# LoRA's first product from X operands in SBUF, and the sums T3 and T4 of W0 stored by the second pair of samples

### Which function is being tuned?

```python
def l0(x, ids, W0, bias, A, Bw):        # x: (8, 512, 2048), W0: (2048, 2048)
    y = einsum('bsd,od->bso', x, W0) + bias
    h = einsum('bsd,brd->bsr', x, A[ids])            # rank 16
    return y + einsum('bsr,bor->bso', h, Bw[ids])

def l1(x, W1, ids):                                  # W1: (8, 2048, 2048)
    return einsum('bsi,boi->bso', x, W1[ids])

x = x + l0(x, ids_lora, W0, bias, A, Bw)
x = x + l1(x, W1, ids_weight)
```

### What was edited?

The LoRA product no longer has units and loads of its own: 28 units per pair in place of 36. It is done in two halves of 16 matmuls, before units P1,2 and P2,1 for sample s and before Q5,2 and Q4,1 for sample t, from the split X operands that the seven products hold in SBUF. For sample t the operands of Q5 and of Q4 stand in, with A or sums of its halves. The first half is copied from PSUM by ScalarE (`copy_h`) and added to the second by VectorE (`add_h`). P7 and Q4 change places, so that two quarters of the result, Y22 and Y12, are finished after P7; Y11 is finished by VectorE and no longer by ScalarE. T3 and T4 are formed by the first pair and by the second, and stored only by the second.

```diff
-    P1, P2, Q5, P6, Q3, P7, Q4 = range(7)
+    P1, P2, Q5, P6, Q3, Q4, P7 = range(7)
+    FORMED = (Q5, P6, Q3, P7)
     ORDER = ((0, 0), (0, 1), (1, 1), (1, 0))
-    UNITS = 36
-    FIRST = (0, 8, 12, 20, 24, 28, 32)
-    WINDOW = (0, 3, 6, 7)
-    HPOS = (1, 2, 4, 5)
+    UNITS = 28
+    Y11, Y21, Y22, Y12 = range(4)
+    ENDS = (P2, Q3, P7, P7)
...
-        return j * UNITS + FIRST[p] + (WINDOW[q] if p in (P1, Q5) else q)
-
-    def h_unit(sample, g):
-
-        return (sample // 2) * UNITS + FIRST[Q5 if sample % 2 else P1] + HPOS[g]
+        return j * UNITS + 4 * p + q
+
+    def h_before(b, half):
+
+        j = b // 2
+        return (unit(j, Q5, 2), unit(j, Q4, 1))[half] if b % 2 else (unit(j, P1, 2), unit(j, P2, 1))[half]
+
+    def h_product(b, half):
+
+        return 7 * (b // 2) + ((Q5, Q4) if b % 2 else (P1, P2))[half]
+
+    h_at = {h_before(b, half): (b, half) for b in range(NB) for half in range(2)}
...
     def summed(j, p):
 
 
-        return j == 0 and p in (Q5, P6, P7, Q4)
+        return (j == 0 and p in (Q5, P6, Q4, P7)) or (j == 1 and p in (Q4, P7))
+
+    def saved(j, p):
+
+        return (j == 0 and p in (Q5, P6)) or (j == 1 and p in (Q4, P7))
 
     def plus_i(j, p, q):
 
-        return ORDER[q] in ((0, 0), (1, 1)) and (p in (P1, Q3) or (j == 0 and p in (Q5, P6, P7)))
+        return ORDER[q] in ((0, 0), (1, 1)) and (p in (P1, Q3) or (summed(j, p) and p != Q4))
 
     def xa_count(pp):
 
         return 5 * (pp // 7) + (1, 2, 3, None, None, 4, 5)[pp % 7]
 
-    def part_step(j, p):
-
-        return unit(j, p, 3) + (9 if p == P2 or (p == Q4 and j < NP - 1) else 5)
+    def part_step(j, quarter):
+
+        if j == NP - 1:
+            return unit(j, ENDS[quarter], 3) + (5, 5, 4, 6)[quarter]
+        return unit(j, ENDS[quarter], 3) + (5, 5, 5, 9)[quarter]
...
-                if n in h_at:
-                    b, g = h_at[n]
-                    load_raw(place_of["w", n], x_units[b, g])
-                    return
                 j, p, q = at[n]
                 c, g = ORDER[q]
                 v = 2 * c + g
                 a11, a12, a21, a22 = quarter(0, 0, c, g), quarter(0, 1, c, g), quarter(1, 0, c, g), quarter(1, 1, c, g)
-                if j > 0:
-                    if j == 1 and p in (Q5, P6, P7, Q4):
-                        wait_saved(sp, unit(0, p, q))
-                    load_raw(place_of["w", n], (a11, a12, w0_made[0, v], w0_made[1, v], a22, w0_made[2, v],
-                                                w0_made[3, v])[p])
-                    return
-                if p in (P6, Q4):
-                    wait_saved(sp, unit(0, Q5 if p == P6 else P6, q))
-                load_raw(place_of["w", n], (a11, a12, a11, w0_made[0, v], a22, a21, w0_made[1, v])[p])
                 if summed(j, p):
-                    load_raw(place_of["+", n], (None, None, a21, a22, None, a22, a12)[p])
+                    if j == 0 and p in (P6, Q4):
+                        wait_saved(sp, unit(0, Q5 if p == P6 else P6, q))
+                    load_raw(place_of["w", n], (None, None, a11, w0_made[0, v], None, w0_made[1, v], a21)[p])
+                    load_raw(place_of["+", n], (None, None, a21, a22, None, a12, a22)[p])
+                else:
+                    if j > 0 and saved(j - 1, p):
+                        wait_saved(sp, unit(j - 1, p, q))
+                    load_raw(place_of["w", n], (a11, a12, w0_made[0, v], w0_made[1, v], a22, w0_made[3, v],
+                                                w0_made[2, v])[p])
...
-            def hi_a(b, g):
-                hu = 4 * b + g
+            def hi_a(b, half):
+
                 act.wait_ge(a_loaded, 16 * (b + 1))
-                if hu >= 2:
-                    act.wait_ge(w_used, h_unit((hu - 2) // 4, (hu - 2) % 4) + 1)
-                nc.scalar.copy(a_rep[hu % 2][:, :, :, 0:RANK],
-                               a_in[:, g * UK:(g + 1) * UK, :].unsqueeze(2).broadcast_to([P, UK, REP, RANK])
-                               ).then_inc(a_hi_done, 1)
+                if b % 2 and half:
+                    act.wait_ge(a_summed, b // 2 + 1)
+                if 2 * b + half >= 1:
+                    act.wait_ge(h_half_summed, 2 * b + half)
+                for g in range(2):
+                    k = (0 if b % 2 else 2 * half) + g
+                    nc.scalar.copy(a_rep[g][:, :, :, 0:RANK],
+                                   a_in[:, k * UK:(k + 1) * UK, :].unsqueeze(2).broadcast_to([P, UK, REP, RANK])
+                                   ).then_inc(a_hi_done, 1)
+
+            def copy_h(b):
+
+                act.wait_ge(h_half_summed, 2 * b + 1)
+                if b >= 2:
+                    act.wait_ge(w_used, b_last(8 * (b // 2 - 1) + (7 if b % 2 else 3)) + 1)
+                nc.scalar.copy(h_half[b % 2], h_ps).then_inc(h_half_copied, 1)
...
-            def take_y11(j, c):
-
-                if j == 0 and c == 0:
-                    act.wait_ge(bias_loaded, 16)
-                if j > 0:
-                    act.wait_ge(y22_stored, 64 * j)
-                for m in range(4):
-                    if m < 2:
-                        act.wait_ge(two_summed, 14 * j + 2 * P2 + c + 1)
-                    else:
-                        act.wait_ge(w_used, unit(j, P2, 2 * c + 1) + 1)
-                    k = 4 * c + m
-                    nc.scalar.activation(rows_of(u, c, m), in_halves(ps[2 * c + m // 2][:, m % 2:m % 2 + 1, :]),
-                                         ACT.Identity, bias=bias[:, k:k + 1]).then_inc(y11_made, 1)
...
-            def lo_a(b, g):
-                hu = 4 * b + g
-                dve.wait_ge(a_hi_done, hu + 1)
-                nc.vector.tensor_tensor(a_rep[hu % 2][:, :, :, RANK:2 * RANK],
-                                        a_in[:, g * UK:(g + 1) * UK, :].unsqueeze(2).broadcast_to([P, UK, REP, RANK]),
-                                        a_rep[hu % 2][:, :, :, 0:RANK].bitcast(F32), ALU.subtract).then_inc(a_lo_done, 1)
+            def lo_a(b, half):
+                if b % 2 and half:
+                    dve.wait_ge(a_lo_done, 4 * b + 2)
+                    nc.vector.tensor_tensor(a_in[:, 0:2 * UK, :], a_in[:, 0:2 * UK, :], a_in[:, 2 * UK:4 * UK, :], ALU.add
+                                            ).then_inc(a_summed, 1)
+                for g in range(2):
+                    k = (0 if b % 2 else 2 * half) + g
+                    dve.wait_ge(a_hi_done, 4 * b + 2 * half + g + 1)
+                    nc.vector.tensor_tensor(a_rep[g][:, :, :, RANK:2 * RANK],
+                                            a_in[:, k * UK:(k + 1) * UK, :].unsqueeze(2).broadcast_to([P, UK, REP, RANK]),
+                                            a_rep[g][:, :, :, 0:RANK].bitcast(F32), ALU.subtract).then_inc(a_lo_done, 1)
+
+            def add_h(b):
+                dve.wait_ge(h_half_summed, 2 * b + 2)
+                dve.wait_ge(h_half_copied, b + 1)
+                nc.vector.tensor_tensor(h_ps, h_ps, h_half[b % 2], ALU.add).then_inc(h_added, 1)
...
             def take_y(j, p, c):
 
+
+                if p == P2 and j > 0 and c == 0:
+                    dve.wait_ge(y22_stored, 64 * j)
                 for m in range(4):
                     wait_two(j, p, c, m // 2)
                     k = 4 * c + m
                     bank = in_halves(ps[2 * c + m // 2][:, m % 2:m % 2 + 1, :])
-                    if p == Q3:
+                    if p == P2:
+                        dve.wait_ge(t1_copied, 4 * j + 2 * c + m // 2 + 1)
+                        nc.vector.scalar_tensor_tensor(rows_of(u, c, m), bank, bias[:, k:k + 1], rows_of(t1, c, m),
+                                                       ALU.add, ALU.add).then_inc(y11_made, 1)
+                    elif p == Q3:
                         nc.vector.scalar_tensor_tensor(rows_of(t1, c, m), bank, bias[:, 8 + k:9 + k], rows_of(t1, c, m),
                                                        ALU.add, ALU.subtract).then_inc(y21_made, 1)
-                    elif p == P7:
+                    elif p == Q4:
                         if m == 0:
                             dve.wait_ge(v5_less_u, 2 * j + c + 1)
+                        nc.vector.scalar_tensor_tensor(rows_of(v5, c, m), bank, bias[:, k:k + 1], rows_of(v5, c, m),
+                                                       ALU.add, ALU.add).then_inc(v5_plus_q4, 1)
+                    else:
                         nc.vector.scalar_tensor_tensor(rows_of(u, c, m), rows_of(u, c, m), bias[:, 8 + k:9 + k], bank,
                                                        ALU.add, ALU.subtract).then_inc(y22_made, 1)
-                    else:
-                        nc.vector.scalar_tensor_tensor(rows_of(v5, c, m), bank, bias[:, k:k + 1], rows_of(v5, c, m),
-                                                       ALU.add, ALU.add).then_inc(y12_made, 1)
-
-            def part_y(j, p):
-
-                tile, kept, parted = {P2: (u, y11_kept, y11_parted), Q3: (t1, y21_kept, y21_parted),
```

(119 more changed lines are left out.)

91 lines of the change are left out of this document (46 added, 45 removed).

### What did one profiled run look like?

The page is one execution under the profiler, slowest core; times in us unless marked ns, Lnnn a source line. Parts: engine busy times, 40 slices in busy tenths (PEclk is TensorE's granted clock), DMA queues, the critical chain, the costliest instruction groups (busy, mean ns, idle before and its releaser), DMA issues.

```text
span 2607.4 us, 26771 instructions
## 1 busy us (share of the span) xinstructions
PE 2541.3 (97%) x11136; PEld 2096.0 (80%) x11136; DVE 1684.7 (65%) x942; ACT 1044.9 (40%) x687; POOL 139.6 (5%) x117
## 2 busy tenths in 40 slices
PE   8989989999999999999999999999999999999999
PEld 6767867788878888788888888888888888888887
DVE  5457565465654665555657777767767776776774
ACT  5313134422244322443224354454535445454542
POOL 0000000000000000000000100101010000101000
PEclk9999999999999999999999999999999999999999
DMA  8587896557765566655577886959678595967854
GB/s 315 194 296 287 298 356 265 205 197 250 245 238 195 209 231 238 234 203 219 205 251 258 259 289 182 350 162 299 233 225 292 179 351 164 290 238 224 297 174 133
DMA packets 138875, 634.13 MB, mean 243 GB/s; under 512 B 13956, under 2 KB 31492, under 8 KB 82692
## 3 DMA queue, kind: packets, MB, share of 16 engines
q1 hardware_dynamic: 112624, 571.58, 59.9%
q0 software_dynamic: 23680, 44.05, 9.6%
q10 hardware_dynamic: 2452, 16.79, 1.6%
HBM read 523.31 MB, written 109.05 MB: 243 GB/s over the span
## 4 chain that ended last, share of the span: by engine, by line
PE 85%; DMA 7%; DVE 3%; ACT 3%; issue 1%; SPq 1%; POOL 0%; ACTq 0%; DVEq 0%; POOLq 0%
PE ps L1257 15%; PE ps L1259 15%; PE ps L1260 15%; PE ps L1165 13%; PE ps L1167 13%; PE ps L1166 13%; DMA raw<-in_base_units 2%; ACT w_hi L698 2%; DMA w_made<-raw 1%; DMA raw<-in_x_units 1%; DMA k_raw<-in_weight_units 1%; PE ps L1175 1%; DVE w_lo L891 1%; DMA b_in<-in_lora_b_rows 1%; DVE xa L910 1%
## 5 line engine op out<-in xcount | busy, mean ns | idle before, releaser
L1165 PE MATMUL ps<-x_hi,w_hi 128*128 128x512 f32 x1776 | 696.4, 392 | 51.2 <-DVE x_lo L915 20.9
L1257 PE MATMUL ps<-w_hi,yc_hi 128*128 128x512 f32 x1792 | 697.3, 389 | 0.5 <-DVE c L1083 0.5
L1260 PE MATMUL ps<-w_hi,yc_lo 128*128 128x512 f32 x1792 | 697.1, 389 | 0.0
L1259 PE MATMUL ps<-w_lo,yc_hi 128*128 128x512 f32 x1792 | 697.1, 389 | 0.0
L1166 PE MATMUL ps<-x_lo,w_hi 128*128 128x512 f32 x1776 | 694.2, 391 | 0.0
L1167 PE MATMUL ps<-x_hi,w_lo 128*128 128x512 f32 x1776 | 694.0, 391 | 0.0
L891 DVE TENSOR_TENSOR w_lo<-raw,w_hi 128x2048 fp32r<-128x2048 f32 x143 | 328.6, 2302 | 333.6 <-ACT w_hi L698 333.0
L698 ACT CAST w_hi<-raw 128x2048 fp32r<-128x2048 f32 x143 | 272.5, 1911 | 526.6 <-PE ps L1167 297.0
L1165 PEld LDWEIGHTS ps<-x_hi,w_hi 128*128 128x128 f32 x1776 | 335.4, 189 | 128.5 <-ACT w_hi L698 40.8
L1257 PEld LDWEIGHTS ps<-w_hi,yc_hi 128*128 128x128 f32 x1792 | 336.3, 188 | 71.1 <-issue 1.2
L1259 PEld LDWEIGHTS ps<-w_lo,yc_hi 128*128 128x128 f32 x1792 | 336.3, 188 | 69.8
(11 more groups left out here) (72 smaller groups left out, 1414.8 us busy)
## 6 DMA issues: line engine op xcount, KB each, us to landing
k_raw<-in_weight_units SPq DMA_DIRECT2D x76, 1024.0 KB, 7.4
raw<-in_base_units SPq DMA_DIRECT2D x71, 1024.0 KB, 6.4
raw<-in_x_units SPq DMA_DIRECT2D x64, 1024.0 KB, 6.5
raw<-w_made SPq DMA_DIRECT2D x56, 1024.0 KB, 6.1
y_in<-y_parts SPq DMA_DIRECT2D x112, 512.0 KB, 6.7
raw<-in_weight_units SPq DMA_DIRECT2D x52, 1024.0 KB, 7.4
xa<-in_x_units SPq DMA_DIRECT2D x39, 1024.0 KB, 7.1
T<-in_weight_units SPq DMA_DIRECT2D x32, 1024.0 KB, 10.9
```

Source lines behind the costliest of these rows:

```text
L1165: nc.tensor.matmul(bank, wh[:, r, o], xh[:, r, :], start=first, stop=False, skip_group_check=True)
L1257: nc.tensor.matmul(bank, yh[:, k, s], kh[:, r, :], start=(starts and r == 0), stop=False, skip_group_check=True)
L1259: nc.tensor.matmul(bank, yh[:, k, s], kl[:, r, :], start=False, stop=False, skip_group_check=True)
L1260: mm = nc.tensor.matmul(bank, yl[:, k, s], kh[:, r, :], start=False, stop=(stops and r == UK - 1), skip_group_check=True)
```

### How fast was the old version?

| | before |
|---|---|
| median of 3 executions (lowest to highest) | 2610.51 us (2609.57 to 2612.61) |
| the profiled execution | 2609.1 us, span 2607.4 us |
| TensorE (PE) matmul busy | 2541.3 us, 97%, 11136 matmuls |
| VectorE (DVE) busy | 1684.7 us, 65%, 942 instructions |
| ScalarE (ACT) busy | 1044.9 us, 40%, 687 instructions |
| moved to and from HBM | 523.31 MB read, 109.05 MB written, 243 GB/s |
| loads of X through `raw` | 64 of 1 MB |
| loads of W0 through `raw`, of stored sums | 71 and 56 of 1 MB |
| TensorE idle before L1165, by releaser | 51.2 us: VectorE `x_lo` L915 20.9, ScalarE `w_hi` L698 19.8, issue 5.6 |

### What was expected?

The prediction took TensorE to bound the kernel, its 11136 matmuls costing about 2523 us. Its terms: 2610.5 - 4 - 17 - 13 - 6 + 10, about 2580 us, range 2560 to 2600 us.

### What happened to the run time?

The edit hardly moved the run time (+0.17%).

| | before | after |
|---|---|---|
| median (lowest to highest) | 2611.12 us (2609.04 to 2615.1, 20 runs) | 2615.32 us (2612.06 to 2619.13, 20 runs) |
| ratio of after to before | | 1.0017, 95% interval 1.001 to 1.0023 |
| span of the profiled execution | 2607.4 us | 2612.6 us |

The change made the kernel slower by 0.17%. The forecast was 2580 us, 2560 to 2600 us.

The account below looks back on a forecast made before the run.

Parts of the forecast that it names:

- TensorE bounds the kernel, the matmul count stays, and only idle time and lowered clock can be won: Whole kernel: 11136 matmuls cost about 2523 us; winnable are about 61 us of idle time and some 15 us of lowered clock.
- 4 us at the start and 17 us where the first pair forms T1 and T2: First pair: four loads, casts and subtractions per unit go, winning 4 us at the start, 12 us idle, 5 us clock.
- 13 us from the cast waits of the later pairs: Later pairs: TensorE's 14.8 us of waits for the cast of W operands mostly go, 13 us won.
- The wait of 11.3 us for an X operand: Placed at the second pair's start after stores of T3 and T4; may move to the third pair; half counted, 6 us.
- 0.6 us for each of 8 samples for the new chain from the second LoRA half to its use: After LoRA's second half: about 3.3 us of addition, cast and subtractions against 12 matmuls of 2.7 us; 5 us cost.
- 5 us where the layers meet: Meeting of the layers: two quarters are now finished together on VectorE, a cost of about 5 us.
- Clock: First pair, where T1 and T2 are formed: 5 us of lowered clock won, part of the 17 us there.
- The strongest way to the other side: 10 us lost at each pair's end, 15 us stall from second pair's stores: 2620 us; chance of slower 0.06.

### Why was the prediction wrong?

The main cause: taking LoRA's first product off the load path gains time, and two things in the same change cost more than it gains. Giving the weight sums T3 and T4 to the second pair of samples cost that pair 20.7 us: it took 348.1 us, and 327.4 us with only the sums put back to the first pair, which in turn grew by 8.6 us. Ending two quarters of the result together with the last product made a Y operand of the second layer late: the 740 matmuls from the meeting of the layers took 187.3 us (167.9 us before), and 172.8 us with only that operand loaded ahead of the stores of Y12, a quarter of the result. With both undone the kernel took 2586.37 us, 0.93% under the kernel before, with the LoRA part and the new order of products untouched: some 24 us of gain, and 28.9 us lost again in the two places.

The prediction added up 30 us of gain; the two profiled executions differ by 5.2 us of loss. Cut at equal counts of matmuls, and with each matmul taken at its undisturbed 226.6 ns, the parts are: the first pair up to its fifth product -20.3 us, its rest +1.9 us; the second pair -5.0 us from its LoRA stages and +20.7 us from its sums; the third and fourth pair -10.1 us; the meeting of the layers +19.4 us; the start and the rest of the second layer -1.5 us.

Point by point:

- *TensorE bounds the kernel, the matmul count stays, and only idle time and lowered clock can be won.* Right. 11136 matmuls in both, and the undisturbed third and fourth pair of the changed kernel run at 227.4 ns per matmul. But 15 us of lowered clock to be won was too much: by the granted clock and the starts of matmuls, 9.0 us were lost to it before (under *Clock* below).
- *4 us at the start and 17 us where the first pair forms T1 and T2.* Right. Up to the first matmul of Q3, the first pair's fifth product, 226.6 us passed for 840 matmuls before and 202.6 us for 824 after (16 of LoRA's come later now). At 226.6 ns each that leaves 36.2 us of idle time and lowered clock before and 15.9 us after: 20.3 us won, where 21 us were forecast.
- *13 us from the cast waits of the later pairs.* Right in itself: 5.0 us in each of the third and fourth pair and in the second once its sums are gone, 15 us. The waits for ScalarE's casts had been 1.0 and 1.8 us at each LoRA stage, and none is left.
- *The wait of 11.3 us for an X operand, at the start of the second pair behind the stores of T3 and T4; it may move to the third pair with the stores, half is counted as won.* This is the step that failed, and in the reading of the trace first. The wait ended at 349.7 us, and the first pair ends at 386 us:

```profile
349.74 0.77 PE L1165 MATMUL ps<-x_hi,w_hi 128*128 128x512 f32 x1 [11.29 <-DVE x_lo L915]
```

  It was in the first pair's last product, Q4 in the old order, one that loads and adds two weight blocks per unit, and was most of the 13.5 us lost there. The chain that ended in it goes back through the two transfers into `b_in`, 8.8 us for the load and 8.7 us for the accumulating one. So it was a price of the product in which sums are formed, not of what came after, and the change has both pairs form these sums. From Q3 on, the first pair lost 15.6 us before; it still loses 17.5 us (waits of 3.6 and 8.9 us in Q4 and the clock behind them) with none of these sums stored. The second pair loses 20.7 us more than with the sums ready. Where 6 us of gain stood, 22.6 us of loss (1.9 + 20.7) came. The forecast gave the second pair's own sums no price at all. With the sums back in the first pair, that pair loses 22.2 and 24.3 us from Q3 on (with and without the Y operand moved), 6.6 and 8.7 us more than before the change: here the new form is worse than the old, and whether by the LoRA chain or by the order of Q4 and P7 stays open.
- *0.6 us for each of 8 samples for the new chain from the second LoRA half to its use.* The mechanism was right, the size too high: 0.9 us for the four samples of the undisturbed pairs, 0.2 us each. In the pairs with sums the same place is where the lateness shows, 8.9 and 12.6 us, but it isn't its cause: with the LoRA result moved ahead in VectorE's order these waits were gone, waits of 5.8 and 8.8 us for X operands came some 40 us later, and the kernel was 4.2 us faster in all.
- *5 us where the layers meet.* The term was mis-sized: 19.4 us. The part that was meant, VectorE's extra work, is the first wait of 3.1 us, which ends with a weight operand that VectorE split behind four sums of Y22. With only the Y operand loaded early, 4.9 us were left of the 19.4 us, which is what was forecast. The larger part was not thought of: SyncE issues in order, and the load of the third Y operand stood behind the four stores of Y12, which now is made last. It was issued 34.3 us after the second layer's first matmul and took 18.9 us (23.3 and 12.7 us before). ScalarE stood 22.9 us with it, and TensorE 12.1 us for a PSUM copy behind it in ScalarE's program.
- *Clock.* The prediction counted 5 us won where the first pair forms T1 and T2. There it came out: matmuls ran at 1.2 GHz for 13.8 us before and 4.5 us after, and half of that is lost. Nothing was put down for the clock elsewhere, and it fell again behind the waits in Q4 of the first and the second pair and at the meeting of the layers. Over the whole kernel the granted clock is 0.5, which is 1.2 GHz, for 30.7 us before and 61.4 us after. TensorE was idle in 12.8 and 28.6 us of these, which costs nothing more; matmuls ran in the other 17.9 and 32.8 us, and half is lost: 9.0 us before, 16.4 us after, 7.4 us more. The chain of the kernel after shows it behind the wait at Q4:

```profile
287.81 0.14 issue
287.95 0.77 PE ps L1218
288.71 0.43 PE ps L1208
289.14 0.43 PE ps L1209
289.56 0.43 PE ps L1210
```

0.43 us from matmul to matmul, where 0.23 us is the rule. The Trainium skill, "TensorE: Matmul & The Clock Gate", section "What's actually happening", gives these two levels, the lower one for an idle TensorE, and says that activity releases the throttle. The trace agrees: in the kernel after, each of the seven stretches at 1.2 GHz began within a wait of TensorE and ended while matmuls ran.

The strongest way to the other side named these very places, the crowding where two quarters end last and the stores in the second pair, at 2620 us. It was given too little weight: the chance of slower was 0.06. (Its terms don't give 2620 us: 15 us and 10 us at three or four ends of pairs, added to 2580 us, are 2625 us or more.) Its reason was half right. The sums cost by their doubled loads and additions more than by their stores: the first pair lost 17.5 us from Q4 on with no sum stored there, and with the eight stores put there the pair took 8.6 us more.

### What carries over to other kernels?

Before moving work that a trace shows next to a stall, place the stall: convert its time into the product or stage it stands in (count matmuls), since the price goes with the stage and is paid in every pair that gets it. Where engines and the load queue all work in order, moving one result forward or one load back moved the wait to the next operand (3.6 and 3.0 us of 20.7 us won); taking the doubled loads out of the stage, with the additions and stores that belong to them, won all of it. When the last result of a stage is made later, follow what stands behind its stores in the issuing queue.

### What did the runs show of the hardware?

- What the lowered clock cost behind a wait did not grow with the wait. The clock fell while TensorE still waited, so part of each stretch at 1.2 GHz lay in idle time. Behind the waits of 8.9, 12.6 and 12.1 us of the kernel after, matmuls ran at 1.2 GHz for 4.3, 4.5 and 5.1 us; behind those of 3.6, 3.2 and 3.1 us, for 5.2, 6.1 and 3.1 us. Half of each is lost, 1.5 to 3.0 us. A short wait is thus the dearer one for its length. Not every short one was followed by a lower clock: gaps between two matmul starts of 3.5 to 4.0 us were (at 266, 610 and 1392 us), one of 2.8 us at 21 us in the kernel with the Y operand loaded early was too; one of 3.0 us at 20 us in the kernel after and one of 3.6 us at 164 us in the kernel before were not.
- Where nothing is late, a stretch of 1440 matmuls takes the same time in every kernel: 327.4 us in pairs three and four of the changed kernel and of all six variants, one profiled execution each. So a stretch cut by counts of matmuls shows a difference of some tenths of a us where whole executions of one kernel scatter by 7 us.
